# Gated expert rows of layers 0 and 1: transposed by VectorE in 32x32 squares and moved by sixteen transfers, instead of transposed by TensorE

**Trace summary.** How to read it: one execution, slowest core, us unless ns; L and a number is a source line. 1 busy time by engine, 2 the same in 40 slices (tenths; PEclk the granted TensorE clock), 3 DMA queues, 4 the chain that set the end, 5 groups by cost and what they waited for, 6 DMA issues and landing times.

```text
span 2325.6 us, 41472 instructions
## 1 busy us (share of the span) xinstructions
PE 2298.1 (99%) x12066; PEld 1989.4 (86%) x12067; DVE 1024.5 (44%) x1945; ACT 650.2 (28%) x1001; POOL 664.7 (29%) x585
## 2 busy tenths in 40 slices
PE   8999999999999999999999999999999989999999
PEld 7788888888888888888888888888888879999998
DVE  6754333333332233333321111111211149999998
ACT  3432222122222222221222212212222224444443
POOL 2202111111111111111153150424200027777775
PEclk9999999999999999999999999999999999999999
DMA  5722333333222233333265464555444459999996
GB/s 186 224 73 79 88 87 87 87 92 92 78 78 78 61 90 87 87 87 88 92 191 165 126 186 122 154 158 157 120 121 120 123 165 316 317 317 318 317 317 236
DMA packets 311280, 346.96 MB, mean 149 GB/s; under 512 B 158211, under 2 KB 214596, under 8 KB 311236
## 3 DMA queue, kind: packets, MB, share of 16 engines
q1 hardware_dynamic: 107108, 210.90, 29.5%
q10 hardware_dynamic: 198496, 118.26, 17.5%
q0 software_dynamic: 5632, 17.24, 2.3%
HBM read 225.22 MB, written 121.08 MB: 149 GB/s over the span
## 4 chain that ended last, share of the span: by engine, by line
PE 97%; DMA 1%; DVE 1%; issue 0%; ACT 0%; ACTq 0%; SPq 0%; DVEq 0%; POOL 0%; POOLq 0%
PE pair L1757 12%; PE pair L1759 11%; PE pair L1758 11%; PE pair L1997 10%; PE pair L1944 10%; PE pair L1946 10%; PE pair L1945 10%; PE pair L1804 4%; PE pair L2002 4%; PE pair L1861 3%; PE pair L1773 2%; PE pair L1775 2%; PE pair L1774 2%; PE pair L1988 2%; PE pair L1809 2%; PE pair L1971 1%
## 5 line engine op out<-in xcount | busy, mean ns | idle before, releaser
L1944 PE MATMUL pair<-w,x_hi 128*128 x1040 | 404.7, 389 | 0.8 <-POOLq L881 0.8
L1945 PE MATMUL pair<-w,x_hi 128*128 x1040 | 404.6, 389 | 0.0
L1946 PE MATMUL pair<-w,x_lo 128*128 x1040 | 404.6, 389 | 0.0
L1757 PE MATMUL pair<-x_hi,m_hi 128*128 128x512 f32 x1024 | 404.1, 395 | 0.0
L1759 PE MATMUL pair<-x_hi,m_lo 128*128 128x512 f32 x1024 | 399.4, 390 | 0.0
L1758 PE MATMUL pair<-x_lo,m_hi 128*128 128x512 f32 x1024 | 399.2, 390 | 0.0
L957 ACT ACTIVATE x_out<-pair,b 128x512 f32<-128x512 f32 x128 | 88.2, 689 | 511.0 <-PE pair L1861 511.0
L1944 PEld LDWEIGHTS pair<-w,x_hi 128*128 128x128 f32 x1040 | 195.2, 188 | 41.6 <-issue 1.2
L1647 DVE TENSOR_TENSOR x_lo<-x_raw,x_hi 128x1024 fp32r<-128x1024 f32 x65 | 86.7, 1334 | 325.6 <-ACT x_hi L1050 325.6
L1946 PEld LDWEIGHTS pair<-w,x_lo 128*128 128x128 f32 x1040 | 195.2, 188 | 40.6
L1945 PEld LDWEIGHTS pair<-w,x_hi 128*128 128x128 f32 x1040 | 195.2, 188 | 40.5
(11 more groups left out here) (337 smaller groups left out, 4125.9 us busy)
## 6 DMA issues: line engine op xcount, KB each, us to landing
x_raw<-x_dram SPq DMA_DIRECT2D x132, 256.0 KB, 3.4
x_dram<-x_out ACTq DMA_DIRECT2D x260, 128.0 KB, 3.4
x_raw<-xt_dram SPq DMA_DIRECT2D x64, 512.0 KB, 5.9
x_dram<-x_out ACTq DMA_DIRECT2D x128, 256.0 KB, 2.6
out_dram<-out_sb ACTq DMA_DIRECT2D x64, 512.0 KB, 5.9
x_sb<-x_dram SPq DMA_DIRECT2D x62, 512.0 KB, 7.2
t_raw<-kpad_dram SPq DMA_DIRECT2D x64, 384.0 KB, 4.2
t_raw<-kpad_dram SPq DMA_DIRECT2D x64, 320.0 KB, 6.0
```

The costliest lines, as they stand in the source:

```text
L1757: pe.matmul(out, w_hi, v_hi, start=start, stop=False)
L1944: pe.matmul(out, slot_hi[:, k, :], hi, start=(k == 0), stop=False)
L1945: pe.matmul(out, slot_hi[:, k, :], lo, start=False, stop=False)
L1946: last = pe.matmul(out, slot_lo[:, k, :], hi, start=False, stop=(k == KB - 1))
```

**Old kernel.**

| what | value |
| --- | --- |
| median of 3 runs | 2326.92 us |
| the profiled execution | 2327.14 us, its span 2325.6 us, granted clock 0.997 |
| TensorE (PE) busy | 2298.1 us, 99% of the span |
| VectorE (DVE) busy | 1024.5 us, 44% |
| ScalarE (ACT) busy | 650.2 us, 28% |
| chain that ended last | PE 97%, DMA 1%, DVE 1% |
| L1835, TensorE's transposes of the gated rows | 64 instructions, 9.6 us busy |
| window 190 to 1190 us (steady tiles) | PE busy 999.16 us, DMA share 0.29 |

**Reference program.**

```python
def _L0_cond_ref(x, language_ids, W, Wr, A, B):
    base = jnp.einsum('btd,od->bto', x, W)
    logits = jnp.einsum('btd,ed->bte', x, Wr) + bias          # bias: 5.0 at the batch's language
    topw, topi = jax.lax.top_k(logits, 2)
    weights = jax.nn.softmax(topw, axis=-1)
    gates = jnp.sum(one_hot(topi, 8) * weights[..., None], axis=-2)
    h = jnp.einsum('btd,erd->bter', x, A)                      # 8 experts, rank 16
    lora_out = jnp.einsum('bter,bte,eor->bto', h, gates, B)
    return base + 2.0 * lora_out

x = x + _L0_cond_ref(x, itok_B_0_7, ...)
x = x + _L1_cond_ref(x, itok_B_0_23, ...)                      # dense layer, bias, one rank-16 adapter per batch
x = x + _L2_cond_ref(x, L2_cond_weight, itok_B_3_7)            # one of 8 dense weights per batch
x = x + _L3_cond_ref(x, ...)                                   # long convolution over the features
```

**Change tried.** VectorE transposes the gated rows in squares of 32 x 32 inside each group of 32 partitions, into a buffer that lies under the low part of the rows. ScalarE then issues sixteen transfers from memory on the chip to memory on the chip, each of 32 partitions by 4 pieces of 32 elements (16 KB), which bring the squares to their partitions in a scratch area that overlaps the gated rows. VectorE splits from that scratch area instead of from TensorE's accumulator. TensorE's four transposes per tile are gone. In a steady tile ScalarE issues the transfers between the stores of blocks 4 and 5; for tile 0 they stand behind block 24 of the 27 of the setup stage. VectorE now waits for the low part at the end of `gated`.

```diff
-        g_parts = [both(nc, f"g{i}", [P, TOK], ctx) for i in range(2)]
+        g_parts, g_squares = [], []
+        for i in range(2):
+            g_parts.append(both(nc, f"g{i}", [P, TOK], ctx))
+            g_squares.append(raw_under(nc, f"g_squares{i}", [P, TOK]))
...
 # ScalarE
+                def move_gates(t, par):
+                    act.wait_ge(squares_turned, t + 1)
+                    of_group = scratch.rearrange("p (s n) -> p s n", s=SUB)
+                    squares = g_squares[par].rearrange("p (s i r) -> p s i r", s=SUB, i=GROUPS)
+                    for i in range(GROUPS):
+                        for q in range(GROUPS):
+                            act.dma_start(of_group[i * SQ:(i + 1) * SQ, :, q * SQ:(q + 1) * SQ],
+                                          squares[q * SQ:(q + 1) * SQ, :, i, :]).then_inc(gates_landed, 16)
...
+                        if ahead and o == 5:
+                            move_gates(t + 1, 1 - par)
                         take(t, o)
...
                     if g == AHEAD:
                         tokens_lo(0)
+                    if g == AHEAD + 2:
+                        move_gates(0, 0)
...
 # VectorE
+                def turn_squares(t, par):
+                    dve.transpose(g_squares[par].rearrange("p (s i r) -> p s i r", s=SUB, i=GROUPS),
+                                  ranks0[:, :, 8:FW].rearrange("p s (i c) -> p s i c", i=GROUPS)
+                                  ).then_inc(squares_turned, 1)
...
                 def gated(t, par):
-                    dve.wait_ge(gates_turned, t + 1)
-                    dve.tensor_copy(g_parts[par][0][:], p_gt[:]).then_inc(g_hi_ready, 1)
+                    dve.wait_ge(gates_landed, (t + 1) * (16 * GROUPS * GROUPS))
+                    dve.tensor_copy(g_parts[par][0][:], scratch).then_inc(g_hi_ready, 1)
                     dve.wait_ge(g_hi_ready, t + 1)
-                    dve.tensor_tensor(g_parts[par][1][:], p_gt[:], g_parts[par][0][:], ALU.subtract
+                    dve.tensor_tensor(g_parts[par][1][:], scratch, g_parts[par][0][:], ALU.subtract
                                       ).then_inc(g_ready, 1)
+                    dve.wait_ge(g_ready, t + 1)
...
                         gate_weights(t + 1)
+                        turn_squares(t + 1, 1 - par)
                     k_tables(t)
...
+                    if g == AHEAD + 2:
+                        dve.wait_ge(block_done, BLOCKS - 2)
+                        turn_squares(0, 0)
...
 # TensorE
-                def turn_gates(t):
-                    pe.wait_ge(gexp_ready, t + 1)
-                    for s in range(SUB):
-                        last = pe.transpose(p_gt[:, s * P:(s + 1) * P], ranks0[:, s, 8:FW], keep["ident"][:])
-                    last.then_inc(gates_turned, 1)
...
-                        if ahead and o == 5:
-                            turn_gates(t + 1)
...
-                    if g == BLOCKS - 2:
-                        turn_gates(0)
```

More of the change, by code:

```diff
@@ L302, in all_layers @@
         gexp_ready = sem("gexp_ready")
-        gates_turned = sem("gates_turned")
+        squares_turned = sem("squares_turned")
+        gates_landed = sem("gates_landed")
         g_hi_ready = sem("g_hi_ready")
```

**Estimate beforehand.** TensorE, busy 99% of the span, was taken to bound the kernel through layers 0 and 1. Transposes saved, -6.9 us, plus the first tile's wait, 2.7, gave -4.2: about 2323 us, 8 times in 10 between 2318 and 2333.

**Effect.** Change in run time: +1.1%.

The change makes the kernel slower: 2353.73 us (median of 4 runs, 2352.26 to 2355.36) against 2327.12 us before, a ratio of 1.0114 with a 95% interval of 1.0102 to 1.0125. The profiled execution spans 2351.9 us against 2325.6.

A forecast was written before the change was run, and what follows sets the result against it.

The forecast's parts named there:

- The gain: TensorE, every tile: removing the four transposes saves about 0.43 us, 6.9 us over 16 tiles.
- The failed step: ScalarE's queue, each tile: sixteen transfer issues at 0.38 us each, as its store of block 4 took.
- the 2.2 us that were to spare: Steady tile: rows ready at 609.6 us, TensorE wants them at 611.8, so nothing is lost.
- Two smaller terms: After the issues, each tile: transfers land after 2.1 us, then VectorE's two passes take 0.69 us each.
- The first tile: Tile 0: passes end at 174.6 us, TensorE wants the rows at 171.9, so it waits some 2.7 us, once.
- The way to the other side: Issues nearer 0.6 us: TensorE waits 1.3 us in 15 tiles, 6 in the first; about 2346 us; slower: chance 0.24.

**Why the prediction was wrong.**

The main cause of the 26.6 us: each of the sixteen transfers occupies ScalarE's queue for 0.62 us, one every 0.65 us, so that a tile's rows need 10.4 us of issues in a row, and TensorE, whose other work runs out earlier, waits for the last of them: 1.1 us in each of fifteen steady tiles, 11.0 us in the first. With four transfers instead of sixteen, the same bytes moved (but to other partitions than the product needs), the kernel took 2318.84 us, below the 2327 of before; with eight of the sixteen issued by SyncE, and the product right, it took 2324.4.

- **The gain was right.** The prediction put TensorE's four transposes per tile at 0.43 us, 6.9 us in all. With the transfers left out the kernel took 2320.14 us, 7.2 us less than the kernel before beside it.

- **The failed step is the price of an issue.** The prediction took 0.38 us for each of the sixteen issues, from ScalarE's store of an output block to memory off the chip. They took 0.62, and 0.65 from one to the next. The store itself takes 0.38 us after the change as well, directly ahead of the sixteen, so the price belongs to the kind of transfer, not to the moment. The prediction had the rows ready 9.6 us after the first issue begins (6.1 for the issues, 2.1 to land, 1.4 for VectorE's passes). In a steady tile they took 12.9 us, from 294.73 to 307.61: 15 x 0.65 = 9.8 to the start of the last issue, 1.9 from there to its landing, 1.2 for the passes. That is 3.3 us more; the 2.2 us that were to spare are used up, and about 1.1 us is lost. Measured is a gap of 1.24 us before the matmuls that need the rows, and 0.87 us per tile on balance.

- **Two smaller terms were wrong the other way.** The issues alone took 4.3 us more than predicted. But the prediction counted its 2.1 us of landing from the end of the last issue, where the row that it read counts from the issue: the last transfer landed only 1.3 us behind the end of the issues. And VectorE's passes took 1.2 us instead of 1.4, since its copy took 0.43 us from the scratch area and not 0.69. That is about 1.0 us back.

- **In the steady tiles nothing but that lateness was lost.** With the same sixteen transfers, as long as ever, begun one block (7 us) earlier, all fifteen steady waits vanished and the kernel took 2332.99 us.

- **The first tile: foreseen, and sized too small.** The prediction had TensorE wait once for some 2.7 us; it waited 10.96. Of the 8.3 us between, 4.3 are the issues (they end at 175.4 us instead of 171.1) and 4.0 the last landing (at 181.5 us, 6.1 us behind the end of the issues, instead of 2.1). The landing is long where the issues run into SyncE's four 512 KB loads of the next tokens, issued from 171.8 us on: with the issues split over two queues they ended before those loads, no landing took over 2.8 us, and the wait was 3.3 us. That the loads alone make the landing long was not tried apart. And the prediction missed a term: behind the wait TensorE's granted clock is 0.50, its lower level of 1.2 GHz, and the next matmuls lose 2.4 us more. With tile 0 turned by TensorE as before, and the other fifteen by transfers, the kernel took 2342.72 us, 11.0 us less than with the change whole, although the tile behind then lost 2.0 us that it had not lost before.

- **The way to the other side was named.** The prediction said that with issues near 0.6 us TensorE would wait 1.3 us in each steady tile and 6 us in the first, and the kernel need about 2346 us. For the steady tiles that is about what was measured, partly by luck: at the 0.65 us that an issue took, the same sum gives 2.1 us per tile, and the two smaller terms took back 1.0. For the first tile it is 7 us too low, and these are the long landing, the clock and the 0.05 us more per issue. The prediction gave the case too small a chance, because it priced sixteen issues by the nearest store on the same queue. The profile before had dearer ones: of ScalarE's other stores, the 128 KB rows of layer 2 took 0.50 us an issue and the stores of its turned blocks 0.56. The 2.2 us to spare were 0.14 us per issue, so that anything above 0.52 us an issue made the rows late; those rows stand on either side of it.

**What to carry to other kernels.**

A transfer costs time on the queue that issues it, and a series is paid one after the other: for transfers as small as these (16 to 64 KB) count the issues, not the bytes, and add them to the path if something waits for the last. Price an issue by the range that the profile shows for that queue, not by the nearest row, and ask how much per issue the reserve allows. If a series is needed, fewer and wider transfers, two queues, or an earlier place each took most or all of the cost off the path here, though the fewer transfers tried did not bring the rows where the product needs them; and one-time edges, such as the first tile of a loop, need a sum of their own.

**What the runs showed of the hardware that was not expected.**

- The issue of a transfer between two places on the chip took 0.61 to 0.67 us on ScalarE's queue whether it had 32 or 128 partitions, 16 or 64 KB, runs of 128 or of 512 bytes, and 0.60 us on SyncE's; ScalarE's stores of 256 KB, with 1,024 runs of 256 bytes each, took 0.38. What makes the one dearer than the other is left open: no run changed one end of the transfer alone.
- The Trainium skill's page "DMA: Bandwidth & Descriptors", section "Anatomy of one DMA — SWDGE (gpsimd) path", gives about 2 us as a transfer's fixed cost, most of it completion, and about 50 ns for the sequencer's dispatch, both for transfers that GpSimd issues. The landing of 1.9 us here, for transfers that ScalarE issues, is close to the first; the second is nowhere near the 0.62 us for which ScalarE's queue was busy with each issue, and it is these that add up.
- VectorE's cast of 128x512 elements took 0.43 us from the scratch area in the memory on the chip, where it took 0.69 us from TensorE's accumulator; so reading from there is no loss.
- After 11 us without a matmul TensorE ran at a granted clock of 0.50 from 182.7 to 186.0 us; with the issues split over two queues, after 3.3 us, at 0.50 from 175.9 to 181.5. After the steady waits of 0.9 to 1.5 us the clock stayed at 1.00; but with tile 0 alone turned by TensorE, the one wait of 1.9 us was followed by 0.50 from 231.9 to 234.9 us. So a short wait can cost nearly as much again behind it: 1.6 us there.
